# DLRM tower: the first ids and the first index come from ScalarE's queue, SyncE begins with table 0, and VectorE makes table 0's one-hots ahead of its subtraction

## The chip, the cores and the metric

One NeuronCore of a Trainium2 chip runs the whole program. The metric is the device time of one execution in microseconds, from 3 runs; lower is better.

## The reference

For 2048 samples, 27 embedding rows of 128 floats are looked up, one from each table. All pairwise dot products of a sample's 27 rows (351) and 16 dense values go through three layers (512, 256, 1).

```python
e = jnp.stack([tbl_0[ids[:, 0]], tbl_1[ids[:, 1]], ..., tbl_26[ids[:, 26]]], axis=1)   # 2048 x 27 x 128
z = jnp.einsum('bnd,bmd->bnm', e, e)[:, c, r]     # c, r: the strict lower triangle, 351 pairs
h = jnp.concatenate([z, dense_ctx], axis=1)       # 367 wide
h = jnp.maximum(h @ W_top1 + b_top1, 0.0)
h = jnp.maximum(h @ W_top2 + b_top2, 0.0)
y = h @ W_top3
```

Tables have 125000, 12500, 1250 or 1000 rows.

## The kernel before

**Two ways to an embedding.** The batch is cut into 8 chunks of 256 samples. Seventeen of the 27 features are gathered by row number: GpSimd issues one indirect transfer for each feature and half chunk (128 rows of 512 bytes), and TensorE transposes what comes (line 485) in five groups of 4, 4, 3, 3 and 3 features per half, into `gather_ps`. The other ten features use tables of 1000 rows. Those ten tables are loaded once, each 125 partitions x 8 rows x 128 floats, and looked up by multiplication with one-hot matrices: VectorE compares the ids of the chunk with row numbers (`make_unit`, line 742) and TensorE multiplies (line 500). So that two passes at reduced precision give the full value, each table is split: ScalarE copies it into `table_hi` (line 699), VectorE subtracts that from the table into `table_lo` (line 749), and every one-hot is multiplied with both.

**Units and their buffers.** A unit is two of a table's eight row positions: two VectorE comparisons, four TensorE matmuls; four units make a table, 40 a chunk. One-hots lie in a ring of four buffers (`one_hot0` to `one_hot3`), so VectorE can make unit u only when TensorE has done unit u - 4 (`unit_free`). `ids_all0` to `ids_all4` hold the chunk's ids, two tables in each, spread to all 128 partitions by the transfer (256 KB). `index0` and `index1` hold the row numbers for the gathers (27 KB for a chunk).

**The start.** Tables come through four staging places that lie in `emb1`; `stage(k % 4)` is free for table k when ScalarE and VectorE have both read table k - 4. The first layer's weights w1 lie there too and are split in the same way (lines 708 and 781), between tables 1 and 2. In `first_order` TensorE does the 40 units of chunk 0 with the five gather groups of its first half mixed in at fixed places: group 0 behind unit 4, group 1 behind unit 9, group 2 behind unit 15, group 3 behind unit 21, group 4 behind unit 26. Each engine has an instruction stream of its own, which it runs in order and which semaphores alone hold to the others. So a TensorE that stands for a gather group doesn't go on with units whose one-hots are ready.

**The steady part.** After that a fixed order of units, gathers, pair products (line 517) and layers (535, 547, 555) fills TensorE, with chunk c+1's lookups beside chunk c's products.

**Who issues what.** SyncE issues nearly all plain loads and stores, GpSimd the gathers, ScalarE only the outputs y and part of the last chunk's transfers. All of a queue's transfers are issued in the order of its program:

```python
            load_index(0, 0)
            load_table(0)
            load_ids(0, 0)
            load_table(1)
```

(SyncE; w1 follows, then tables 2 and 3 with the next ids, then `load_index(1, 1)`, and from table 4 on each waits for its staging place.) GpSimd waits for `index_ready[0]` before its first gather. VectorE's part:

```python
                table_low(k)
                for u in range(k * UNITS_PER_TABLE, (k + 1) * UNITS_PER_TABLE):
                    make_unit(0, u)
```

Of the kernel before, what the change touches and what calls it, by code (L numbers as in the profile page):

```python
# [14 lines left out]
P = 128  # L15
# [142 lines left out]
def dlrm_tower(nc, dense_t, ids, lookup_ids, tables, w1, b1, w2, b2, w3, y_out):  # L158
# [6 lines left out]
    with ExitStack() as ctx:  # L165
# [140 lines left out]
        def load_pairs(engine, p, k, to, ready):  # L306
# [7 lines left out]
            src = bass.AP(x_dram.tensor, base, runs + [[1, CHUNK]])  # L314
            engine.dma_start(to.z[row:row + n * rows_in_run, tile, :], src).then_inc(ready, 16)

        block = ctx.enter_context(nc.Block())

        @block.sync
        def _(sp):  # L320
            for h in range(HALVES):
                sp.sem_inc(x_written[h], DMA_FREE)
            sp.sem_inc(z_ready, DMA_FREE)

            def load_index(c, p):
                sp.dma_start(index[p][:, :, :].rearrange("p h f -> p (h f)"), ids[bass.ds(c * P, P), :]).then_inc(index_ready[p], 16)

            def load_ids(c, part):
                src = lookup_ids[bass.ds(c, 1), part, :].rearrange("c b -> (c b)")
                sp.dma_start(ids_all[part][:, :, :].rearrange("p k b -> p (k b)"), src.partition_broadcast(P)  # L330
                             ).then_inc(ids_ready[part], 16)

            def load_table(k):
                src = tables[LOOKUP[k]].rearrange("(p r) d -> p (r d)", r=PART_ROWS)
                for part in (slice(0, EVEN_PARTS), slice(EVEN_PARTS, LOOKUP_PARTS)):
                    sp.dma_start(stage(k % STAGES)[part, :], src[part, :]).then_inc(stage_in[k % STAGES], 16)  # L336

            def prefetch_ids(c, part):

                sp.wait_ge(unit_ready, (c - 1) * N_UNITS + (part + 1) * UNITS_PER_PART)  # L340
                settle(sp)
                load_ids(c, part)

            def prefetch_index(c, p):

                sp.wait_ge(transposed, (c - 1) * N_GATHERS + ROWS_FREE)
                settle(sp)
                load_index(c, p)

            def load_dense(c, to, ready):  # L350
                sp.dma_start(to.z[PAIR_ROWS:K_ROWS[0], 0, :],
                             dense_t[0:DENSE_ROWS[0], bass.ds(c * CHUNK, CHUNK)]).then_inc(ready, 16)
                sp.dma_start(to.z[PAIR_ROWS:K_ROWS[1], 1, :],
                             dense_t[DENSE_ROWS[0]:DENSE, bass.ds(c * CHUNK, CHUNK)]).then_inc(ready, 16)

            def load_z(c, p):

                sp.wait_ge(l3_full, c + L3_FREE)
                settle(sp)
                load_dense(c, usual, z_ready)  # L360
                for h in range(HALVES):
                    sp.wait_ge(x_written[h], (c + 1) * X_WRITES + DMA_FREE)
                settle(sp)
                for k in range(len(PAIR_RUNS)):
                    load_pairs(sp, p, k, usual, z_ready)

            def store_grams(c, p, h, samples=range(GROUP)):

                sp.wait_ge(gram_out, c * N_GRAMS + (h + 1) * HALF_GRAMS + GRAM_FREE)
                settle(sp)  # L370
                for s in samples:
                    store_sample(sp, p, h, s)

            load_index(0, 0)
            load_table(0)
            load_ids(0, 0)
            load_table(1)
            k0 = 0
            for k in range(K_TILES):
                for part in (slice(0, W1_EVEN), slice(W1_EVEN, K_ROWS[k])):  # L380
                    sp.dma_start(w1_sb[part, k, :], w1[k0 + part.start:k0 + part.stop, :]).then_inc(w1_in, 16)  # L381
                k0 += K_ROWS[k]
            for k in range(2, STAGES):
                load_table(k)
                load_ids(0, k - 1)
            load_index(1, 1)
            for k in range(STAGES, N_LOOKUP):

                sp.wait_ge(table_hi_ready, k - STAGES + 1)
                sp.wait_ge(table_lo_ready, k - STAGES + 1)  # L390
                load_table(k)
                if k - 1 < ID_PARTS:
                    load_ids(0, k - 1)
            for part in range(ID_PARTS):
                prefetch_ids(1, part)
            sp.dma_start(w2_sb[:, :, :], w2.rearrange("(k p) o -> p k o", p=P)).then_inc(weights_in, 16)
            sp.dma_start(w3_sb[:, :], w3).then_inc(weights_in, 16)
            sp.dma_start(b1_sb[:, :], b1).then_inc(weights_in, 16)
            sp.dma_start(b2_sb[:, :], b2).then_inc(weights_in, 16)

            sp.wait_ge(z_cleared, 1)

            def next_chunk(c, p):
                prefetch_index(c + 2, p)
                for part in range(LATE_PART - 1):
                    prefetch_ids(c + 2, part)
                store_grams(c, p, 0)
                prefetch_ids(c + 2, LATE_PART - 1)

            def step(c, p):  # L410
                store_grams(c - 1, 1 - p, 1)
                for part in range(LATE_PART, ID_PARTS):
                    prefetch_ids(c + 1, part)
                load_z(c - 1, 1 - p)

                sp.wait_ge(z_ready, (c - 1) * Z_READS + DMA_FREE)
                next_chunk(c, p)

            next_chunk(0, 0)
            with sp.Fori(0, N_CHUNKS // 2 - 1) as i:  # L420
                step(i * 2 + 1, 1)
                step(i * 2 + 2, 0)
            last = N_CHUNKS - 1
            store_grams(last - 1, 0, 1)
            load_dense(last, final, final_z_ready)
            load_z(last - 1, 0)

            sp.wait_ge(z_ready, (last - 1) * Z_READS + DMA_FREE)
            store_grams(last, 1, 0)
            store_grams(last, 1, 1, SP_SAMPLES)  # L430
            for h in range(HALVES):
                sp.wait_ge(x_written[h], N_CHUNKS * X_WRITES + DMA_FREE)
            for k in SP_RUNS:
                load_pairs(sp, 1, k, final, final_z_ready)

            for part in range(LATE_PART):
                sp.wait_ge(ids_ready[part], (N_CHUNKS + 1) * 16)
            sp.wait_ge(index_ready[N_CHUNKS % 2], (N_CHUNKS // 2 + 1) * 16)
            sp.wait_ge(y_stored, 16 * N_CHUNKS + DMA_FREE)
# [155 lines left out]
        def _(act):  # L595
# [2 lines left out]
            act.sem_inc(gram_out, GRAM_FREE)  # L598
            act.sem_inc(y_ready, 1)
            act.sem_inc(y_stored, DMA_FREE)  # L600

            def copy_gather(c, p, k):
                h, g = divmod(k, len(SLOTS))
# [126 lines left out]
        def _(dve):  # L730
            def make_unit(c, u):

                k, part = divmod(u, UNITS_PER_TABLE)
                if u % UNITS_PER_PART == 0:

                    dve.wait_ge(ids_ready[u // UNITS_PER_PART], (c + 1) * 16)

                dve.wait_ge(unit_free, c * N_UNITS + u + 1)
                table_ids = ids_all[u // UNITS_PER_PART][0:LOOKUP_PARTS, k % TABLES_PER_PART, :]
                for r in range(UNIT_ROWS):  # L740
                    row = part * UNIT_ROWS + r
                    last = nc.vector.tensor_scalar(one_hot[u % UNIT_RING][:, r, :], table_ids,  # L742
                                                   row_number[0:LOOKUP_PARTS, row:row + 1], None, ALU.is_equal)
                last.then_inc(unit_ready, 1)

            def table_low(k):

                dve.wait_ge(table_hi_ready, k + 1)
                nc.vector.tensor_tensor(table_lo[:, k, :, :].rearrange("p r d -> p (r d)"), stage(k % STAGES),  # L749
                                        table_hi[:, k, :, :].rearrange("p r d -> p (r d)").bitcast(fp32),  # L750
                                        ALU.subtract).then_inc(table_lo_ready, 1)
# [24 lines left out]
            for k in range(N_LOOKUP):  # L776
                if k == TABLES_AHEAD:

                    dve.wait_ge(w1_hi_ready, 1)
                    for n in range(K_TILES):  # L780
                        last = nc.vector.tensor_tensor(w1_lo[0:K_ROWS[n], n, :], w1_sb[0:K_ROWS[n], n, :],  # L781
                                                       w1_hi[0:K_ROWS[n], n, :].bitcast(fp32), ALU.subtract)
                    last.then_inc(w1_split, 1)
                table_low(k)
                for u in range(k * UNITS_PER_TABLE, (k + 1) * UNITS_PER_TABLE):
                    make_unit(0, u)

            for u in range(UNIT_RING):
                make_unit(1, u)
# [58 lines left out]
```

## Time and profile before

| | us |
|---|---|
| median of 3 runs | 390.89 |
| lowest, highest | 389.17, 391.58 |
| profiled execution | 388.71 |
| its span, first to last instruction | 386.9 |
| TensorE busy (matmul) | 361.5 (93%) |
| GpSimd busy | 262.1 (68%) |
| VectorE busy | 230.2 (59%) |
| ScalarE busy | 179.5 (46%) |

The profiled execution is one run of its own, 2.18 us below the median; 1.8 us of it lie outside the span. Times inside the trace count from the span's start. Busy shares are averages over a start, in which tables come in, and a long steady part. "PE" is TensorE's matmuls, "DVE" VectorE, "ACT" ScalarE, "POOL" GpSimd, "SPq" the issuing of transfers on SyncE; a transfer's row there is the time of the issue alone, and the same holds for GpSimd's DMA_INDIRECT rows.

### The profile page before, as it was taken

The page shows a single profiled execution, that of the slowest core. Times are in us where ns is not written, and L with a number is a line of the kernel's source. Part 1 is how long each engine was busy: PE and PEld are TensorE (multiplying, and loading weights), DVE is VectorE, ACT ScalarE, POOL GpSimd, SP SyncE. Part 2 cuts the span into 40 slices and gives each one's busy share as a digit, 9 for nine tenths or more (in the row PEclk, how much of TensorE's full clock was granted, in tenths as well). Part 3 has the DMA queues.
Part 4 walks back from the last instruction along what each step waited for, and adds up shares of the span by engine and source line. Part 5 has one row for each costly group of instructions (what it writes and reads, how often), then busy time and mean ns, then how long its engine had stood idle before and what let it go on. Part 6 is the DMA issues. An engine that isn't in the chain of part 4 may idle for free.

```text
span 386.9 us, 9249 instructions
## 1 busy us (share of the span) xinstructions
PE 361.5 (93%) x3024; PEld 345.0 (89%) x3024; DVE 230.2 (59%) x687; ACT 179.5 (46%) x382; POOL 262.1 (68%) x279
## 2 busy tenths in 40 slices
PE   0686799999999999999999999999999999998977
PEld 1685699999999999989999999989999999977965
DVE  3799987688752777448762786448762676431010
ACT  2444245554463445434463445434463445437523
POOL 5777747777777777777777777777777777772000
PEclk9879999999999999999999999999999999999989
DMA  7999542844365317432275317532265316423210
GB/s 178 254 258 236 158 117 57 200 96 117 94 159 120 92 53 183 112 85 85 79 171 119 93 51 173 116 89 80 86 168 115 93 50 181 109 68 82 45 37 1
DMA packets 68557, 45.08 MB, mean 117 GB/s; under 512 B 53478, under 2 KB 56934, under 8 KB 68535
## 3 DMA queue, kind: packets, MB, share of 16 engines
q1 hardware_dynamic: 58237, 26.65, 29.0%
q0 software_dynamic: 8704, 17.84, 17.5%
q10 hardware_dynamic: 1594, 0.31, 0.4%
q8 instruction: 12, 0.20, 0.2%
q14 instruction: 10, 0.08, 0.1%
HBM read 39.02 MB, written 5.76 MB: 116 GB/s over the span
## 4 chain that ended last, share of the span: by engine, by line
PE 85%; DMA 5%; DVE 4%; ACT 2%; SPq 1%; issue 1%; ACTq 0%
PE lookup_ps L500 35%; PE gram_ps L517 25%; PE layer_ps L535 9%; PE gather_ps L485 7%; PE layer_ps L547 7%; DMA emb<-tbl 3%; DMA emb<-w 2%; DVE one_hot L742 2%; PE layer_ps L555 2%; DVE table_lo L749 1%; SPq L381 1%; SPq L336 1%; ACT w_hi L708 0%; DVE w_lo L781 0%; ACT z_hi L623 0%
## 5 line engine op out<-in xcount | busy, mean ns | idle before, releaser
L455 POOL DMA_INDIRECT rows<-tbl,index x272 | 261.3, 961 | 88.5 <-issue 77.8
L742 DVE TENSOR_SCALAR one_hot<-ids_all,row_number 125x256 fp32r<-125x256 int32 x648 | 207.8, 380 | 104.1 <-PE lookup_ps L500 100.4
L500 PE MATMUL lookup_ps<-one_hot,table_hi 125*128 125x256 f32 x640 | 178.8, 310 | 17.1 <-DVE one_hot L742 17.1
L500 PE MATMUL lookup_ps<-one_hot,table_lo 125*128 125x256 f32 x640 | 162.0, 283 | 0.0
L500 PEld LDWEIGHTS lookup_ps<-one_hot,table_hi 125*128 125x128 f32 x640 | 122.9, 192 | 23.1 <-issue 17.4
L500 PEld LDWEIGHTS lookup_ps<-one_hot,table_lo 125*128 125x128 f32 x640 | 123.4, 193 | 0.2
L517 PE MATMUL gram_ps<-emb 128*104 128x108 f32 x1024 | 114.4, 256 | 1.6 <-issue 0.8
L517 PEld LDWEIGHTS gram_ps<-emb 128*104 128x104 f32 x1024 | 106.5, 169 | 2.3 <-ACT emb L609 1.0
L291 ACT COPY gram<-gram_ps 104x432 f32<-104x432 f32 x128 | 66.5, 519 | 86.5 <-PE gram_ps L517 83.0
L609 ACT ACTIVATE emb<-gather_ps 128x384 f32<-128x384 f32 (+1 forms) x80 | 42.7, 534 | 21.5 <-PE gather_ps L485 18.7
L485 PE MATMUL gather_ps<-identity,rows 128*128 128x128 f32 x272 | 43.2, 274 | 2.6 <-DMA rows<-tbl,index 2.0
L615 ACT ACTIVATE emb<-lookup_ps 128x256 f32<-128x256 f32 x80 | 30.6, 382 | 19.6 <-PE lookup_ps L500 19.6
L485 PEld LDWEIGHTS gather_ps<-identity,rows 128*128 128x128 f32 x272 | 31.9, 142 | 3.2 <-DMA rows<-tbl,index 2.2
L535 PE MATMUL layer_ps<-z_hi,w_hi 128*128 128x256 f32 (+2 forms) x96 | 28.1, 293 | 1.9 <-DVE z_lo L756 1.9
L535 PE MATMUL layer_ps<-z_hi,w_lo 128*128 128x256 f32 (+2 forms) x96 | 27.9, 290 | 0.0
L535 PE MATMUL layer_ps<-z_lo,w_hi 128*128 128x256 f32 (+2 forms) x96 | 27.8, 290 | 0.0
L535 PEld LDWEIGHTS layer_ps<-z_hi,w_hi 128*128 128x128 f32 (+2 forms) x96 | 19.1, 199 | 2.4 <-issue 2.4
L547 PE MATMUL layer_ps<-z,w_sb 128*128 128x256 f32 x84 | 20.7, 380 | 0.1
L646 ACT ACTIVATE z<-layer_ps,b_sb 128x256 f32<-128x256 f32 x21 | 9.2, 472 | 23.7 <-PE layer_ps L535 22.4
L699 ACT ACTIVATE table_hi<-emb 125x1024 fp32r<-125x1024 f32 x10 | 10.6, 1059 | 18.6 <-DMA emb<-tbl 18.6
L535 PEld LDWEIGHTS layer_ps<-z_lo,w_hi 128*128 128x128 f32 (+2 forms) x96 | 19.2, 200 | 0.0
L535 PEld LDWEIGHTS layer_ps<-z_hi,w_lo 128*128 128x128 f32 (+2 forms) x96 | 19.0, 198 | 0.0
(35 smaller groups left out, 101.7 us busy)
## 6 DMA issues: line engine op xcount, KB each, us to landing
ids_all<-lookup_ids SPq DMA_DIRECT2D x44, 256.0 KB
gram_dram<-gram SPq DMA_DIRECT2D x62, 87.8 KB
emb<-tbl SPq DMA_DIRECT2D x10, 448.0 KB
rows<-tbl,index POOLq DMA_INDIRECT x272
z<-gram_dram SPq DMA_DIRECT2D x14, 117.0 KB
z<-gram_dram SPq DMA_DIRECT2D x7, 91.0 KB
emb<-w SPq DMA_DIRECT2D x3, 192.0 KB
emb<-tbl SPq DMA_DIRECT2D x10, 52.0 KB
```

The source lines that it names most:

```text
L291: nc.scalar.copy(gram[h][:, :, :, t:t + T_PER_BANK], src).then_inc(gram_out, 1)
L455: pool.indirect_dma_start(rows[g][:, j * DIM:(j + 1) * DIM], None, tables[f], bass.IndirectOffsetOnAxis(index[p][:, h, f:f + 1], 0)).then_ ...
L485: last = nc.tensor.transpose(gather_ps[k % GATHER_BANKS][:, j * P:(j + 1) * P], rows[g][:, j * DIM:(j + 1) * DIM], identity[:, :])
L500: last = nc.tensor.matmul(lookup_ps[k % LOOKUP_BANKS], table[:, k, row, :], one_hot[u % UNIT_RING][:, r, :], start=(row == 0 and table is ...
L517: last = nc.tensor.matmul(gram_ps[b % GRAM_BANKS][0:FIRST_COLS, t * COLS:(t + 1) * COLS], group[:, 0:FIRST_COLS], group, start=True, stop= ...
L535: last = nc.tensor.matmul(layer_ps[bank][:, j * CHUNK:(j + 1) * CHUNK], w_half[0:K_ROWS[k], k, o * P:(o + 1) * P], z_half[0:K_ROWS[k], k, ...
L547: last = nc.tensor.matmul(layer_ps[o][:, 0:CHUNK], w2_sb[:, k, o * P:(o + 1) * P], to.h1[k], start=(k == 0), stop=(k == o1_tiles - 1))
L609: nc.scalar.activation(dst, src, ACT.Copy).then_inc(gather_out, 1)
L615: nc.scalar.activation(emb[p][:, :, len(GATHER) + k, :], src, ACT.Copy).then_inc(lookup_out, 1)
L646: last = nc.scalar.activation(to.h1[o], layer_ps[bank][:, j * CHUNK:(j + 1) * CHUNK], ACT.Relu, bias=b1_sb[:, o:o + 1])
L699: nc.scalar.activation(table_hi[:, k, :, :].rearrange("p r d -> p (r d)"), stage(k % STAGES), ACT.Copy).then_inc(table_hi_ready, 1)
L742: last = nc.vector.tensor_scalar(one_hot[u % UNIT_RING][:, r, :], table_ids, row_number[0:LOOKUP_PARTS, row:row + 1], None, ALU.is_equal)
```

## The change

Two helpers, `load_index` and `load_ids`, take the engine that issues. SyncE no longer loads the first index and the first ids; ScalarE issues both at the head of its stream, ids first. VectorE makes the four units of table 0 first and subtracts table 0 behind them; the other tables keep their order.

```diff
@@ def load_index, load_ids: moved out of block.sync, the engine is a parameter @@
+        def load_index(engine, c, p):
+            engine.dma_start(index[p][:, :, :].rearrange("p h f -> p (h f)"), ids[bass.ds(c * P, P), :]
+                             ).then_inc(index_ready[p], 16)
+
+        def load_ids(engine, c, part):
+            src = lookup_ids[bass.ds(c, 1), part, :].rearrange("c b -> (c b)")
+            engine.dma_start(ids_all[part][:, :, :].rearrange("p k b -> p (k b)"), src.partition_broadcast(P)
+                             ).then_inc(ids_ready[part], 16)
...
@@ block.sync @@
-            load_index(0, 0)
             load_table(0)
-            load_ids(0, 0)
             load_table(1)
...
@@ block.scalar @@
             act.sem_inc(y_stored, DMA_FREE)
+            load_ids(act, 0, 0)
+            load_index(act, 0, 0)
...
@@ block.vector @@
-                table_low(k)
+                if k > 0:
+                    table_low(k)
                 for u in range(k * UNITS_PER_TABLE, (k + 1) * UNITS_PER_TABLE):
                     make_unit(0, u)
+                if k == 0:
+
+                    table_low(k)
```

On SyncE, the head of its program before. `tbl_4` and `tbl_5` are the inputs of tables 0 and 1; a table goes in two transfers.

```order
L326 DMA index0<-ids 128x54
L336 DMA emb1<-tbl_4 112x1024
L336 DMA emb1<-tbl_4 13x1024
L330 DMA ids_all0<-lookup_ids 128x512
L336 DMA emb1<-tbl_5 112x1024
L336 DMA emb1<-tbl_5 13x1024
```

And after:

```order
L337 DMA emb1<-tbl_4 112x1024
L337 DMA emb1<-tbl_4 13x1024
L337 DMA emb1<-tbl_5 112x1024
L337 DMA emb1<-tbl_5 13x1024
L380 DMA emb1<-w1 96x512
```

Index and ids are gone from between the tables; everything behind moved up by two issues.

On ScalarE, before, from its first instruction to the copies of w1:

```order
L699 ACT_TABLE_LOAD
L699 ACTIVATE table_hi<-emb1 125x1024 x2
L708 ACTIVATE w1_hi<-emb1 128x512
L708 ACTIVATE w1_hi<-emb1 122x512
L708 ACTIVATE w1_hi<-emb1 117x512
```

And after:

```order
L323 DMA ids_all0<-lookup_ids 128x512
L318 DMA index0<-ids 128x54
L700 ACT_TABLE_LOAD
L700 ACTIVATE table_hi<-emb1 125x1024 x2
L709 ACTIVATE w1_hi<-emb1 128x512
L709 ACTIVATE w1_hi<-emb1 122x512
L709 ACTIVATE w1_hi<-emb1 117x512
```

Two transfers now stand ahead of the table load and of the first copy.

On VectorE, before, from the constants to table 1's first one-hots:

```order
L773 CAST row_number<-row_number_int 128x8
L749 TENSOR_TENSOR table_lo<-emb1,table_hi 125x1024
L742 TENSOR_SCALAR one_hot0<-ids_all0,row_number 125x256 x2
L742 TENSOR_SCALAR one_hot1<-ids_all0,row_number 125x256 x2
L742 TENSOR_SCALAR one_hot2<-ids_all0,row_number 125x256 x2
L742 TENSOR_SCALAR one_hot3<-ids_all0,row_number 125x256 x2
L749 TENSOR_TENSOR table_lo<-emb1,table_hi 125x1024
L742 TENSOR_SCALAR one_hot0<-ids_all0,row_number 125x256 x2
```

And after:

```order
L774 CAST row_number<-row_number_int 128x8
L743 TENSOR_SCALAR one_hot0<-ids_all0,row_number 125x256 x2
L743 TENSOR_SCALAR one_hot1<-ids_all0,row_number 125x256 x2
L743 TENSOR_SCALAR one_hot2<-ids_all0,row_number 125x256 x2
L743 TENSOR_SCALAR one_hot3<-ids_all0,row_number 125x256 x2
L750 TENSOR_TENSOR table_lo<-emb1,table_hi 125x1024 x2
L743 TENSOR_SCALAR one_hot0<-ids_all0,row_number 125x256 x2
```

Table 0's eight comparisons now stand ahead of both subtractions, which follow one another (`x2`).

## Rows read from the trace of the kernel before

**Rows 1.** the chain of waits, first 70 us: start us, us, what
```profile
6.15 8.27 DMA emb<-w
...
19.61 12.54 DMA emb<-tbl
...
44.42 1.18 DVE table_lo L749
...
46.33 1.89 PE lookup_ps L500 x12
```

**Rows 2.** stretches: busy us by engine, granted clock (PEclk), DMA share, GB/s
```profile
2.00:4.00 2.00, 0.00 (x0) 0.00 (x0) 0.00 (x0) 0.40 (x1) 0.17 (x1) 1.00 0.75 202
4.00:6.00 2.00, 0.00 (x0) 0.00 (x0) 0.00 (x0) 0.34 (x1) 1.70 (x2) 1.00 1.01 195
6.00:8.00 2.00, 0.00 (x0) 0.00 (x0) 1.18 (x2) 0.71 (x1) 1.39 (x3) 1.00 0.98 276
8.00:16.40 8.40, 5.25 (x26) 4.81 (x27) 6.41 (x19) 2.73 (x4) 6.56 (x7) 1.00 1.06 249
16.50:23.20 6.70, 5.53 (x27) 5.26 (x26) 6.70 (x15) 3.56 (x6) 5.18 (x6) 0.50 1.05 253
23.20:36.00 12.80, 9.34 (x66) 8.12 (x66) 12.30 (x32) 5.23 (x10) 9.75 (x11) 1.00 1.04 249
46.40:386.90 340.50, 334.14 (x2863) 320.80 (x2863) 192.38 (x598) 161.03 (x354) 228.49 (x240) 0.99 0.41 102
```

**Rows 3.** VectorE in time: start us, us, operation [idle before it]
```profile
17.96 1.22 DVE L749 TENSOR_TENSOR table_lo<-emb,table_hi 125x1024 fp32r<-125x1024 f32 x1
19.09 2.52 DVE L742 TENSOR_SCALAR one_hot<-ids_all,row_number 125x256 fp32r<-125x256 int32 x8
...
22.73 2.63 DVE L742 TENSOR_SCALAR one_hot<-ids_all,row_number 125x256 fp32r<-125x256 int32 x8
...
29.40 1.22 DVE L749 TENSOR_TENSOR table_lo<-emb,table_hi 125x1024 fp32r<-125x1024 f32 x1 [0.29 <-ACT table_hi L699]
...
33.26 1.22 DVE L749 TENSOR_TENSOR table_lo<-emb,table_hi 125x1024 fp32r<-125x1024 f32 x1 [0.20 <-ACT table_hi L699]
```

**Rows 4.** TensorE in time, 8 to 22 us
```profile
8.72 0.55 PE L500 MATMUL lookup_ps<-one_hot,table_hi 125*128 125x256 f32 x1 [8.72 <-DVE one_hot L742]
...
15.67 0.66 PE L485 MATMUL gather_ps<-identity,rows 128*128 128x128 f32 x4 [1.97 <-DMA rows<-tbl,index]
...
16.76 0.42 PE L500 MATMUL lookup_ps<-one_hot,table_hi 125*128 125x256 f32 x1
...
18.26 0.42 PE L500 MATMUL lookup_ps<-one_hot,table_lo 125*128 125x256 f32 x1
...
21.69 1.05 PE L485 MATMUL gather_ps<-identity,rows 128*128 128x128 f32 x4
```

**Rows 5.** SyncE's queue in time, its first three issues
```profile
0.95 0.42 SPq L326 DMA_DIRECT2D index<-ids  x1
1.42 0.91 SPq L336 DMA_DIRECT2D emb<-tbl  x2
2.37 0.36 SPq L330 DMA_DIRECT2D ids_all<-lookup_ids  x1
```

**Rows 6.** ScalarE in time, its first two operations
```profile
1.11 1.28 ACT L699 ACT_TABLE_LOAD   x1 [1.11 <-PEq L826]
5.66 1.06 ACT L699 ACTIVATE table_hi<-emb 125x1024 fp32r<-125x1024 f32 x1 [3.26 <-DMA emb<-tbl]
```

**Rows 7.** GpSimd in time: its first, fourth, eighth and 35th gather
```profile
3.83 1.10 POOL L455 DMA_INDIRECT rows<-tbl,index  x1 [2.24 <-issue]
...
7.72 1.15 POOL L455 DMA_INDIRECT rows<-tbl,index  x1 [0.30 <-issue]
...
13.40 0.94 POOL L455 DMA_INDIRECT rows<-tbl,index  x1 [0.31 <-issue]
...
51.78 0.94 POOL L455 DMA_INDIRECT rows<-tbl,index  x1 [4.00 <-PE gather_ps L485]
```

More of the change, by code:

```diff
@@ L323, in _ @@
             sp.sem_inc(z_ready, DMA_FREE)
[L325 to L331, printed above, removed]
             def load_table(k):
@@ L341, in prefetch_ids @@
                 settle(sp)
-                load_ids(c, part)
+                load_ids(sp, c, part)
             def prefetch_index(c, p):
@@ L347, in prefetch_index @@
                 settle(sp)
-                load_index(c, p)
+                load_index(sp, c, p)
             def load_dense(c, to, ready):
@@ L384, in _ @@
                 load_table(k)
-                load_ids(0, k - 1)
-            load_index(1, 1)
+                load_ids(sp, 0, k - 1)
+            load_index(sp, 1, 1)
             for k in range(STAGES, N_LOOKUP):
@@ L392, in _ @@
                 if k - 1 < ID_PARTS:
-                    load_ids(0, k - 1)
+                    load_ids(sp, 0, k - 1)
             for part in range(ID_PARTS):
```

## The prediction

> **What bounds the kernel now.** I read the chain of waits first. Its last part begins at 46.33 us with TensorE's lookups [rows 1]; in the 340.5 us from there to the end TensorE is busy 334.14 us, at a granted clock of 0.99 [rows 2]. The change touches nothing there, so all that it can do is move the moment at which that stretch begins. Ahead of it the reader is to see three things that take turns. First the transfer of w1, from 6.15 to 14.42 us; then the transfer of a table, 19.61 to 32.15 us, that VectorE takes at 33.26; then VectorE alone, table by table, to 45.60 us [rows 1, 3]. Next the stretches: from 4 us to 36 us the 16 DMA engines are busy without a gap (shares of 1.01, 0.98, 1.06, 1.05 and 1.04) [rows 2]. So the order in which bytes are asked for decides what comes early, and whatever is asked for first pushes something else back. Then VectorE's own rows: one table costs it 1.22 us of subtraction and 2.52 us of one-hots, and from 17.96 us on it idles only twice before its last table, 0.29 us at 29.40 and 0.20 us at 33.26 [rows 3]. Last the rows of TensorE and GpSimd: the first four transposes of gathered rows start at 15.67 us, 1.97 us after TensorE had nothing else that its order lets it do, ended by the landing of the gathers [rows 4].
>
> **The change part by part.**
>
> *SyncE begins with table 0.* The index load held its queue from 0.95 to 1.42 us, the ids load 0.36 us from 2.37 [rows 5]. Table 0 is now issued 0.47 us earlier, and table 1 and w1 0.47 + 0.40 = 0.87 us earlier (0.36 and the gap behind it). DMA engines move the same bytes, and are full from 4 us on, so of the 0.87 only the earlier beginning of the flow counts: w1 and each table land about 0.47 us earlier. Taken alone, both transfers of the chain, and so the end, move by -0.47 us.
>
> *First ids and first index from ScalarE's queue.* ScalarE's first work is a table load at 1.11 us, and it waits 3.26 us until table 0 is there at 5.66 [rows 6]. Two issues of about 0.4 us (SyncE's rows) and a later table load end at some 3.2 us: hidden, with 2.4 us to spare. The cost is another: GpSimd can gather nothing before index0 has landed. Today the index is the first load of all, asked for at 0.95, and the first gather is issued at 3.83 [rows 5, 7]. Now it is asked for at about 1.11 + 0.4 = 1.5 us, behind 256 KB of ids on its own queue and beside 500 KB of table 0. No row shows a load in that position, so it is bounded. Below: if it took the 2.88 us from issue to first gather that it takes today, the first gather would come at 4.4 us, 0.6 us later. Above: if table 1 also passes it, 27 + 500 + 256 + 500 KB = 1283 KB (1314 thousand bytes) lie before it. Summing the rates from 2 us on (202, 195 and 276 GB/s over 2 us each) gives 404, 794 and 1346 thousand bytes at 4, 6 and 8 us [rows 2]; 1314 is reached at 7.9. In between: index, table 0 and ids are 783 KB, 802 thousand bytes, reached at 6.0 us, and 0.47 us earlier with the new start: 5.6. Index and table 0, 540 thousand bytes, are reached at 4.7 us today and ScalarE gets table 0 at 5.66, so the slowest engine and the receipt add 1.0: the index is there at 6.6 us. GpSimd needs something before its first issue; today it is at most 1.8 us (no bytes are counted before 2 us), and I take 0.7. That gives 7.3 us, **3.5 us later than today**. The upper bound becomes 7.9 - 0.5 + 1.0 + 0.7 = 9.1 us, 5.3 us later. I take 3.5: two queues fed within half a microsecond of each other share the engines, and these are the bytes queued by then.
>
> *What hangs on the gathers.* From GpSimd's first gather to TensorE's first transpose pass 15.67 - 3.83 = 11.84 us, of which 6.80 lie behind the end of the fourth issue (7.72 + 1.15 = 8.87) [rows 4, 7]: with the DMA engines full, a gather takes that long. So transposes start at 15.67 + 3.5 = 19.2 us. Queued behind them on TensorE, in its fixed order, are units 5, 6 and 7, whose one-hots are made by then. Today unit 6 begins at 16.76 and unit 7's last matmul, the eighth from there, 1.50 us later at 18.26: 0.21 each, four to a unit, so the three buffers are free at 16.8, 17.6 and 18.5 [rows 4]; 3.5 us later is 20.3, 21.1 and 22.0. VectorE has four one-hot buffers: units 9, 10 and 11 wait for just these. They end at 20.9, 21.7 and 22.6 us, where table 2's end at 19.09 + 2.52 = 21.61 today [rows 3]: **+1.0 us**. TensorE does units 8 and 9 from 22.0 to 23.7 us and then wants the second group. Its fourth gather ends its issue at 13.40 + 0.94 = 14.34 [rows 7]; with 6.80 behind it the rows are there at 21.1, just ahead of the transposes at 21.69 [rows 4], and 3.5 us later at 24.6. Four transposes at the low clock take 0.8, units 10 and 11 0.85 each: free at 26.3 and 27.1. VectorE's units 14 and 15 wait for them and end at 26.9 and 27.7 us, where table 3's end at 22.73 + 2.63 = 25.36 today: **+2.4 us**. The third group is wanted at about 28.5; its last gather is three issues further, 1.30 us each ((7.72 - 3.83) / 3), so it lands at 14.34 + 3.9 + 6.80 + 3.5 = 28.5: even, and later groups have more room.
>
> *What is given back.* The tables land earlier, by the 0.47 and by the gathers that now stand back (3.5 us at one 64 KB gather in 1.25 us are 0.18 MB, 0.7 us at the 253 GB/s of rows 2), so the two waits of VectorE, 0.29 + 0.20 = 0.49 us, go. Net 2.4 - 0.5 = **+1.9 us** when TensorE's last stretch begins. The -0.47 of the first part isn't added: w1's earlier landing frees VectorE at about 16.9 instead of 17.96 [rows 3], and it then stands idle for the buffers.
>
> *The clock.* After the idle time ahead of 15.67 us TensorE ran from 16.5 to 23.2 us at a granted 0.50, the 1.2 GHz level, its matmuls 0.21 us apart [rows 2, 4]; I have used that pace, since the idle time ahead of the transposes is now longer. At the other level (half of that, 0.11 apart) the same sum gives units 10 and 11 free at 25.4 and 25.9, table 3's one-hots at 26.7, +1.3 and net +0.8 us.
>
> *Table 0's one-hots ahead of its subtraction.* Now the one-hots take 2.52 us as soon as ids0 is there (about 6 us) and the subtraction 1.2 behind them. If the ids come by 5.7, TensorE starts up to 1 us ahead of today's 8.72 [rows 4]; if at 7, the subtraction ends at 10.7 and it starts 2 us later. Both are covered: the next thing on TensorE is table 1's unit 4, and behind it it stands for the gathers until 15.67. I count nothing; uncovered it would be up to 1 us either way.
>
> *GpSimd further on.* It stands 4.00 us for TensorE at 51.78 [rows 7]; a delay of 3.5 us fits into that.
>
> The sum: 388.71 us for the profiled execution (span 386.9) becomes 390.6; on the median of 390.89, 2.18 above it, **392.8 us**.
>
> **The rivals.** *Index in time, only the issue time saved.* In the sum above each microsecond of the index's delay counts in full, so at 3.5 - 1.9 = 1.6 us of delay nothing is lost; with less, the buffers are free in time and the -0.47 stays, -0.5 us: 390.4. For it: the index is only 27 KB and on a queue of its own engine. Against it: the 6.80 us of a 64 KB gather, which also has a queue of its own [rows 4, 7]. The Trainium skill (DMA: Bandwidth & Descriptors, Issuing engines are not separate DMA queues) says that issuing from several engines only saves the time of initiating, since all run on the same 16 engines; by that rule alone this case is the result, 390.4. The trace agrees on the shared engines: both kinds of queue together keep them at 1.05 from 16.5 to 23.2 us [rows 2].
>
> *It cancels.* The index comes about 2 us later, and what the buffers cost is what the earlier tables return: 390.9, within 0.3.
>
> *Much later.* Table 1 passes the index (5.3 us), and every step above grows by 1.8: +3.7; with the low clock lasting beyond 27 us some 0.7 more: 394.6 to 395.3, slower by 1%. For it: a saturated start. It decides from an index 5.5 us later than today.
>
> *The change doesn't do what it says.* ScalarE's two loads are first in its order, nothing waits ahead of them, so no more than 1 in 50.
>
> **How the numbers follow.** 1% is 3.9 us, about what a measurement of this kernel can tell from no change. Chances: forecast (index 2.5 to 4.8 us later, 391.4 to 394.1) 0.58; index in time 0.20; cancels 0.11; much later 0.09; other 0.02. The range holds the forecast, the cancelling case, most of the first rival and the lower part of "much later": 390.0 to 394.9. Faster by over 1% needs 3.9 us where the first part offers 0.5: 0.01. Slower by over 1%: 0.08. Within 1%: 0.91. The sign is fairly firm: 0.7 for slower.
>
> **What would show it.** GpSimd's first gather at about 7.3 us (4.4 in the rival); TensorE's first transposes at 19.2, ended by the gathers' landing, with 5 us or more idle ahead of them; VectorE idle for TensorE ahead of one-hots near 20 and 25 us, a wait that today's profile doesn't have; w1 landing at about 13.3 instead of 14.42; table 9's subtraction ending at 47.5 instead of 45.60; TensorE's last stretch unchanged in length. The forecast is wrong if the gathers, being issued later, take clearly less than 6.80 us to land, if the index slips past table 0, or if the clock is granted in full from 19 us on.

## The result: 0.6% slower, by a late index

| | before | changed |
|---|---|---|
| median, us | 389.84 (26 runs) | 392.03 (26 runs) |
| lowest, highest | 387.20, 391.58 | 390.15, 393.61 |
| profiled execution, its span | 388.71, 386.9 | 391.02, 389.2 |

The ratio of changed to before is 1.0059, with a 95% interval of 1.0042 to 1.0076: 2.3 us, plus or minus 0.7. The forecast was +1.9 us (392.8 from the first three runs' median of 390.89); from 26 runs that median is 389.84, so the changed time itself came out at 392.0.

**Two queues at the head.** In the changed kernel, ScalarE's queue and engine in time (start us, us, operation):

```profile
1.11 0.39 ACTq L323 DMA_DIRECT2D ids_all<-lookup_ids  x1
1.53 0.45 ACTq L318 DMA_DIRECT2D index<-ids  x1
2.02 1.28 ACT L700 ACT_TABLE_LOAD   x1 [2.02 <-issue]
7.00 1.06 ACT L700 ACTIVATE table_hi<-emb 125x1024 fp32r<-125x1024 f32 x1 [3.71 <-DMA emb<-tbl]
...
12.19 1.67 ACT L709 ACTIVATE w_hi<-emb 128x512 fp32r<-128x512 f32 x3 [1.88 <-DMA emb<-w]
```

and SyncE's first issue and GpSimd's first, fourth, eighth and 35th gather:

```profile
0.94 1.68 SPq L337 DMA_DIRECT2D emb<-tbl  x4
```

```profile
8.34 1.18 POOL L454 DMA_INDIRECT rows<-tbl,index  x1 [6.76 <-issue]
...
12.69 0.99 POOL L454 DMA_INDIRECT rows<-tbl,index  x1 [0.31 <-issue]
...
18.01 0.94 POOL L454 DMA_INDIRECT rows<-tbl,index  x1 [0.30 <-issue]
...
54.92 0.94 POOL L454 DMA_INDIRECT rows<-tbl,index  x1 [2.94 <-PE gather_ps L484]
```

Table 0 is asked for at 0.94 us instead of 1.42. Yet ScalarE has it at 7.00, not 5.66 as in [rows 6]: 256 KB of ids came in beside it (in e1 below, where the same ids are asked for 0.43 us later, it is 5.37). w1 is there at 12.19, 2.2 us earlier than the 14.42 of [rows 1]. The index is asked for at 1.53 us, and the first gather, at 3.83 in [rows 7], is issued at 8.34.

**What hangs on it.** The chain of waits of the changed kernel (start us, us, what), to set beside [rows 1]:

```profile
1.53 5.70 DMA index<-ids
...
12.69 8.00 DMA rows<-tbl,index
20.73 1.11 PE gather_ps L484 x4
21.85 2.57 PE lookup_ps L499 x12
24.45 0.62 DVE one_hot L743 x2
...
47.35 1.19 DVE table_lo L750
...
49.27 4.41 PE lookup_ps L499 x28
```

In [rows 1] the early chain ran over the transfers of w1 and of a table. Now it runs over the index (1.53 + 5.70 = 7.23 us), GpSimd's issues and the gathers' landing (20.69 us), and then over TensorE's units into VectorE. TensorE in time, for [rows 4]:

```profile
10.42 0.55 PE L499 MATMUL lookup_ps<-one_hot,table_hi 125*128 125x256 f32 x1 [10.42 <-ACT table_hi L700]
...
20.73 1.11 PE L484 MATMUL gather_ps<-identity,rows 128*128 128x128 f32 x4 [5.71 <-DMA rows<-tbl,index]
21.50 0.56 PE L499 MATMUL lookup_ps<-one_hot,table_hi 125*128 125x256 f32 x1
...
23.99 0.41 PE L499 MATMUL lookup_ps<-one_hot,table_lo 125*128 125x256 f32 x1
...
25.97 0.66 PE L484 MATMUL gather_ps<-identity,rows 128*128 128x128 f32 x4
26.38 0.36 PE L499 MATMUL lookup_ps<-one_hot,table_hi 125*128 125x256 f32 x1
```

It stands 5.71 us for the first group of gathers where it stood 1.97. The second group, at 25.97, has no wait ahead of it. VectorE in time, for [rows 3]:

```profile
6.89 2.19 DVE L743 TENSOR_SCALAR one_hot<-ids_all,row_number 125x256 fp32r<-125x256 int32 x8 [5.19 <-issue]
...
16.77 1.25 DVE L750 TENSOR_TENSOR table_lo<-emb,table_hi 125x1024 fp32r<-125x1024 f32 x1
17.94 0.66 DVE L743 TENSOR_SCALAR one_hot<-ids_all,row_number 125x256 fp32r<-125x256 int32 x2
22.74 0.62 DVE L743 TENSOR_SCALAR one_hot<-ids_all,row_number 125x256 fp32r<-125x256 int32 x2 [4.14 <-PE lookup_ps L499]
23.59 1.47 DVE L743 TENSOR_SCALAR one_hot<-ids_all,row_number 125x256 fp32r<-125x256 int32 x4 [0.24 <-PE lookup_ps L499]
...
26.11 2.52 DVE L743 TENSOR_SCALAR one_hot<-ids_all,row_number 125x256 fp32r<-125x256 int32 x8
...
47.28 1.27 DVE L750 TENSOR_TENSOR table_lo<-emb,table_hi 125x1024 fp32r<-125x1024 f32 x1
```

The 4.14 us ahead of 22.74 are the ring of four buffers. Unit 8 was made at 17.94, and unit 9 had to wait for unit 5, which lay behind the gathers on TensorE. Table 2's one-hots end at 23.59 + 1.47 = 25.06 us (21.61 in [rows 3]), table 3's at 28.63 (25.36), table 9's subtraction at 48.55 (45.60). VectorE never idles between table 2's one-hots and there, so what it lost at 22.7 is kept, less the 0.49 us of waits for tables that are gone.

The same stretches as [rows 2], the last one now from 49.3 us (busy us by engine, granted clock, DMA share, GB/s):

```profile
2.00:4.00 2.00, 0.00 (x0) 0.00 (x0) 0.00 (x0) 1.28 (x1) 0.00 (x0) 1.00 0.91 235
4.00:6.00 2.00, 0.00 (x0) 0.00 (x0) 0.00 (x0) 0.00 (x0) 0.00 (x0) 1.00 0.92 181
6.00:8.00 2.00, 0.00 (x0) 0.00 (x0) 1.11 (x5) 0.99 (x1) 0.00 (x0) 1.00 1.05 306
...
16.50:23.20 6.70, 2.47 (x12) 2.47 (x13) 2.56 (x6) 1.31 (x2) 4.92 (x6) 0.68 1.05 253
...
49.30:389.20 339.90, 333.13 (x2863) 319.45 (x2863) 190.45 (x598) 161.07 (x354) 229.28 (x241) 1.00 0.41 102
```

TensorE is busy 2.47 us of the 6.70 from 16.5, against 5.53. The last stretch begins 2.94 us later than in [rows 1] (49.27 against 46.33) and takes 339.9 us instead of 340.6. More than that last difference is one row of before, near its end, in which the clock was granted at its lower level (0.50) for 3.4 us, which cost some 1.7 us; the changed kernel's profile has no such row:

```profile
374.90:378.30 3.40, 3.40 (x18) 3.40 (x18) 0.00 (x0) 0.84 (x2) 0.00 (x0) 0.50 0.00 0
```

So but for the clock the changed kernel's last stretch would be about 1 us longer than that of before. 0.39 us of it are TensorE's wait for gathers at 111.60 us; the rest is unexplained.

Such profiles are single executions. The kernel with VectorE's new order alone, whose queues are those of before, began its last stretch at 48.19 us in its profile and was no slower in twelve runs. e2 began it at 48.15 us and was no slower either. So a start in one profile is good to about 2 us (that of before is an early one), and a verdict on less than that rests on the timed runs.

### The profile page after: what moved, and what is told of

It reads as the page before. It is cut to its first block, busy times and chain, and to the rows that moved or that the text cites. A ratio compares the mean times of both kernels' runs of the same rounds, so it can differ in the third digit from the quotient of the medians.

```text
span 389.2 us, 9248 instructions
## 1 busy us (share of the span) xinstructions
PE 360.2 (93%) x3024; PEld 343.6 (88%) x3024; DVE 228.4 (59%) x687; ACT 179.5 (46%) x382; POOL 261.6 (67%) x279
## 4 chain that ended last, share of the span: by engine, by line
PE 83%; DVE 6%; DMA 5%; issue 2%; ACT 1%; POOL 1%; ACTq 0%; POOLq 0%
PE lookup_ps L499 35%; PE gram_ps L516 24%; PE layer_ps L534 9%; PE gather_ps L484 7%; PE layer_ps L546 7%; DVE one_hot L743 4%; DMA rows<-tbl,index 3%; DVE table_lo L750 2%; PE layer_ps L554 2%; DMA index<-ids 1%; POOL rows L454 1%; ACT z_hi L624 0%; ACT emb L610 0%; ACT emb L647 0%; ACT z L647 0%
## 5 line engine op out<-in xcount | busy, mean ns | idle before, releaser
L499 PE MATMUL lookup_ps<-one_hot,table_hi 125*128 125x256 f32 x640 | 178.8, 309 | 16.5 <-ACT table_hi L700 11.5
L534 PE MATMUL layer_ps<-z_hi,w_lo 128*128 128x256 f32 (+2 forms) x96 | 27.1, 283 | 0.0
L546 PE MATMUL layer_ps<-z,w_sb 128*128 128x256 f32 x84 | 20.7, 380 | 0.1
L534 PEld LDWEIGHTS layer_ps<-z_hi,w_hi 128*128 128x128 f32 (+2 forms) x96 | 18.3, 191 | 2.4 <-issue 2.4
L647 ACT ACTIVATE z<-layer_ps,b_sb 128x256 f32<-128x256 f32 x21 | 9.2, 472 | 23.7 <-PE layer_ps L534 22.4
L534 PEld LDWEIGHTS layer_ps<-z_lo,w_hi 128*128 128x128 f32 (+2 forms) x96 | 18.4, 192 | 0.0
L546 PEld LDWEIGHTS layer_ps<-z,w_sb 128*128 128x128 f32 x84 | 15.3, 190 | 2.3 <-ACT h_rest L647 0.5
```

Of the source, the lines that this page charges most:

```text
L499: last = nc.tensor.matmul(lookup_ps[k % LOOKUP_BANKS], table[:, k, row, :], one_hot[u % UNIT_RING][:, r, :], start=(row == 0 and table is ...
L534: last = nc.tensor.matmul(layer_ps[bank][:, j * CHUNK:(j + 1) * CHUNK], w_half[0:K_ROWS[k], k, o * P:(o + 1) * P], z_half[0:K_ROWS[k], k, ...
L546: last = nc.tensor.matmul(layer_ps[o][:, 0:CHUNK], w2_sb[:, k, o * P:(o + 1) * P], to.h1[k], start=(k == 0), stop=(k == o1_tiles - 1))
L647: last = nc.scalar.activation(to.h1[o], layer_ps[bank][:, j * CHUNK:(j + 1) * CHUNK], ACT.Relu, bias=b1_sb[:, o:o + 1])
```

## Experiments

Twelve kernels, each timed 12 times beside the kernel before. The three columns of times are of one profiled execution each: first gather issued, first transposes on TensorE, begin of the last stretch.

| kernel | first gather | first transposes | last stretch | ratio to before, 95% interval |
|---|---|---|---|---|
| before | 3.83 | 15.67 | 46.33 | 1 |
| changed | 8.34 | 20.73 | 49.27 | 1.0059 (1.0042 to 1.0076) |
| e1 index first on ScalarE | 6.17 | 17.77 | 48.54 | 0.9996 (0.9965 to 1.0026) |
| e2 index back on SyncE | 3.84 | 15.88 | 48.15 | 1.0005 (0.9976 to 1.0035) |
| e3 VectorE's order alone | 3.75 | 15.82 | 48.19 | 1.0011 (0.9980 to 1.0041) |
| e4 index late alone | 7.27 | 21.11 | 49.38 | 1.0040 (1.0011 to 1.0068) |
| e5 changed, gathers later | 8.41 | 22.96 | 44.88 | 0.9968 (0.9944 to 0.9991) |
| e6 before, gathers later | 3.90 | 24.21 | 47.42 | 1.0007 (0.9982 to 1.0033) |
| e7 only the index on ScalarE | 6.31 | 18.46 | 47.10 | 1.0001 (0.9975 to 1.0027) |
| e8 e1, gathers later | 6.23 | 24.04 | 45.52 | 0.9982 (0.9960 to 1.0004) |
| e9 changed, VectorE's old order | 8.29 | 21.62 | 50.10 | 1.0075 (1.0049 to 1.0100) |
| e10 index on GpSimd's queue | 6.78 | 20.43 | 49.28 | 1.0032 (1.0005 to 1.0058) |
| e11 e10, gathers later | 6.75 | 23.54 | 46.93 | 0.9984 (0.9961 to 1.0007) |
| e12 e1, gathers half as far back | 6.35 | 19.73 | 45.41 | 0.9979 (0.9952 to 1.0006) |

The theory: the late index costs, through GpSimd, TensorE's fixed order and VectorE's ring. Its rivals: that table 0 shares its time with ids from a second queue, or that VectorE's new order costs.

### Which part of the change: e1 to e4, e9

```diff
 e1, from the changed kernel
-            load_ids(act, 0, 0)
-            load_index(act, 0, 0)
+            load_index(act, 0, 0)
+            load_ids(act, 0, 0)
 e2, from the changed kernel
+            load_index(sp, 0, 0)
             load_table(0)
...
-            load_index(act, 0, 0)
 e3, from the kernel before: VectorE's part of the change, nothing else
 e4, from the kernel before
-            load_index(0, 0)
             load_table(0)
             load_ids(0, 0)
+            load_index(0, 0)
 e9, from the changed kernel: VectorE's part undone
```

> The changed kernel with ScalarE's two loads swapped: index first, ids behind it. My theory (the index is late because it stands behind 256 KB of ids and beside table 0, and the gathers, TensorE's fixed order and VectorE's ring hand that on): first gather at 4 to 5.5 us instead of 8.34, TensorE's idle time ahead of its first transposes back to 2 to 3 us, ratio to before 0.997 to 1.002. Rival 'two queues' (ids from a second queue delay table 0, 7.00 instead of 5.66 us, and that is the loss): stays at about 1.006. Rival 'VectorE's order': stays at about 1.006.

> The changed kernel with the index back at the head of SyncE's queue; ids from ScalarE and VectorE's new order stay. My theory: first gather at 3.8 us, ratio 0.998 to 1.001. Rivals 'two queues' and 'VectorE's order': about 1.006.

> The kernel before with VectorE's new order for table 0 alone. My theory: TensorE starts later than 8.72 us (ids land after table 0 in the one queue, so the subtraction moves back by up to 2.5 us), all of it hidden behind the gathers' landing: ratio 0.999 to 1.001. Rival 'VectorE's order': 1.003 to 1.006.

> The kernel before with the first index load moved behind table 0 and the first ids in SyncE's own queue; no second queue, VectorE's order of before. My theory: first gather at 8 to 9.5 us, TensorE stands 5 to 7 us ahead of its first transposes, VectorE waits 4 us or more for buffers near 18 to 23 us, ratio 1.005 to 1.010. Rivals 'two queues' and 'VectorE's order': 0.999 to 1.001.

> The changed kernel with VectorE's order for table 0 as before (subtraction, then one-hots); the two loads stay on ScalarE's queue. My theory: the order counts nothing beside a late index: first gather at 8 to 8.5 us, ratio to before 1.004 to 1.007. Rival 'VectorE's order does part of the harm': 1.001 to 1.003.

Undoing the index's place, in either way, removes the loss (e1, e2); putting the index late into the kernel before, in one queue and with nothing else changed, brings most of it (e4: 1.0040 of 1.0059, with wide intervals). VectorE's order alone changes nothing that can be told (e3), and undoing it in the changed kernel doesn't help (e9; its interval runs up to 1.0100, so the order may even save a little there, which 1.0059 against 1.0075 doesn't decide). e9's ratio lies just above the 1.004 to 1.007 that I expected.

e4 in the trace, first GpSimd, then TensorE, then VectorE:

```profile
7.27 1.72 POOL L455 DMA_INDIRECT rows<-tbl,index  x1 [5.69 <-issue]
```

```profile
21.11 1.11 PE L485 MATMUL gather_ps<-identity,rows 128*128 128x128 f32 x4 [7.76 <-DMA rows<-tbl,index]
...
26.38 0.66 PE L485 MATMUL gather_ps<-identity,rows 128*128 128x128 f32 x4 [0.92 <-DMA rows<-tbl,index]
```

```profile
23.11 0.62 DVE L742 TENSOR_SCALAR one_hot<-ids_all,row_number 125x256 fp32r<-125x256 int32 x2 [5.62 <-PE lookup_ps L500]
```

The same marks as in the changed kernel: 7.76 us of TensorE ahead of the transposes, 5.62 us of VectorE for a buffer, with table 0 at its old place. I had expected more of e4: a first gather at 8 to 9.5 us, where it came at 7.27, and a ratio of 1.005 to 1.010. The index of e4 is asked for 0.74 us later than in the changed kernel, behind the same table 0 and ids, and yet it is there 1.1 us earlier (6.16 against 7.23 us). What differs is that in e4 all stand in one queue, with table 1 behind the index, while in the changed kernel table 1 is asked for on SyncE's queue 0.3 us behind the index; no run parts the two. e2 answers the first rival the other way round: there table 0 is later still, and the kernel is no slower. ScalarE in e2:

```profile
8.53 1.06 ACT L700 ACTIVATE table_hi<-emb 125x1024 fp32r<-125x1024 f32 x1 [5.71 <-DMA emb<-tbl]
```

ScalarE in e4 shows the other side of late gathers. SyncE issues w1 at 3.67 us there, as before (3.69), and w1 is there at 12.22 us, not 14.44:

```profile
12.22 1.67 ACT L708 ACTIVATE w_hi<-emb 128x512 fp32r<-128x512 f32 x3 [2.50 <-DMA emb<-w]
```

So the earlier w1 doesn't need the earlier issue, which points to the gathers: they start 3.4 us later and leave the DMA engines to w1. How much they give is less sure, since e3 and e6, with the queues and the first gather of before, have w1 at 13.50 and 13.62 us.

e1 missed its expectation in one point: the index at the head of ScalarE's queue gave a first gather at 6.17 us, not 4 to 5.5. That is 2.3 us later than before, and still no loss in the timed runs.

### How the lateness is handed on: e5, e6, e8

```diff
 e5, from the changed kernel; e6, from the kernel before; e8, from e1
-    ... spread(gathers_of(0, 0), 0.05, 0.75))
+    ... spread(gathers_of(0, 0), 0.25, 0.95))
```

> The changed kernel with the five gather groups of chunk 0's first half placed later in TensorE's and ScalarE's common order (behind units 12, 17, 23, 29 and 34 instead of 4, 9, 15, 21 and 26). My theory (the late gathers cost only because TensorE stands for them with units 5 to 7 queued behind, and VectorE's ring with them): the index is as late as in the changed kernel (first gather 8 to 8.5 us), but VectorE no longer waits 4 us for buffers, table 9's subtraction ends at 44 to 46 us instead of 48.5, ratio to before 0.995 to 0.999. Rival 'late gathers crowd the DMA engines later on' or 'GpSimd is the bound': stays at 1.004 to 1.006.

> The kernel before with the same later places of the gather groups. My theory: VectorE hardly waits for TensorE there today, its chain hangs on w1's and the tables' landing, so little changes: ratio 0.998 to 1.001. Rival 'the fixed order costs even without a late index': 0.994 to 0.997.

> The changed kernel with the index ahead of the ids on ScalarE's queue and the gather groups at the later places. My theory: no wait of VectorE for TensorE and none of TensorE for gathers, the start is set by the landing of w1 and the tables and by VectorE; table 9's subtraction ends at 44 to 46 us; ratio to before 0.995 to 0.999, and no better than the changed kernel with later gathers alone, since the index's lateness is then covered. If the index's lateness costs in another way too, this one is 0.002 or more below that one.

e5 leaves the index as late as in the changed kernel and only stops TensorE from standing for it (ScalarE's copies of the gathered rows move too, as both engines follow one order). GpSimd and TensorE in e5:

```profile
8.41 1.15 POOL L454 DMA_INDIRECT rows<-tbl,index  x1 [6.83 <-issue]
```

```profile
22.96 0.60 PE L484 MATMUL gather_ps<-identity,rows 128*128 128x128 f32 x4
...
44.88 0.36 PE L499 MATMUL lookup_ps<-one_hot,table_hi 125*128 125x256 f32 x1 [1.04 <-DVE one_hot L743]
```

The transposes at 22.96 us have no wait ahead of them, and table 9's subtraction starts at 42.89 us (47.28 in the changed kernel). The ratio goes from 1.0059 to 0.9968. So the lateness by itself, and any crowding of the DMA engines later on, was not the cost. It takes both: take away the lateness (all of it in e2, half in e1) or TensorE's early place for the gathers (e5), and the loss is gone. The same edit on the kernel before does nothing (e6, 1.0007), as VectorE hardly waits for TensorE there. With e6 beside e5 one sees the other half: the 0.4% between their ratios, some 1.5 us, goes with an earlier w1 and earlier tables once TensorE no longer stands in their way. In the profiles w1 is there at 12.00 us in e5 and at 13.62 in e6, and VectorE waits for each of tables 2 to 6 in e6 (2.50 us in all) and for none of them in e5. The two kernels differ in the whole change, so this is read from the traces and not tested alone.

e5's profile begins its last stretch 4.4 us earlier than the changed kernel's but ends only 1.2 us earlier. TensorE's waits in e5 from 50 us on (us in total, times, longest):

```profile
PE gather_ps L484 <- DMA rows<-tbl,index: 1.8, 2, 1.6
```

1.8 us of them are gathers, near 108 us: GpSimd, which starts at 8.41 us and is busy all the time, comes late to the second chunk. In the changed kernel that was 0.4 us, in e8 0.2. That is where a late index can cost even with the order mended; the timed runs don't show it, as e8, with the earlier index, is no better than e5 (0.9982 against 0.9968). The rest of the 3.2 us is nearly all the clock: e5's profile has a row at the lower level near its end, as before's has, of some 3.4 us, and the changed kernel's has none.

```profile
376.00:379.00 3.00, 3.00 (x16) 3.00 (x16) 0.00 (x0) 0.64 (x2) 0.00 (x0) 0.50 0.00 0
```

### Other ways for the index: e7, e10 to e12

```diff
 e7, from the changed kernel: ids back between tables 0 and 1 on SyncE, VectorE's part undone
 e10, from e7: load_index(act, 0, 0) gone; at the head of GpSimd's program
+            pool.dma_start(index[0][:, :, :].rearrange("p h f -> p (h f)"), ids[bass.ds(0, P), :]).then_inc(index_first, 16)
...
+            pool.wait_ge(index_first, 16)
+            pool.sem_inc(index_ready[0], 16)
 e11, from e10
-    ... spread(gathers_of(0, 0), 0.05, 0.75))
+    ... spread(gathers_of(0, 0), 0.25, 0.95))
 e12, from e1
-    ... spread(gathers_of(0, 0), 0.05, 0.75))
+    ... spread(gathers_of(0, 0), 0.15, 0.85))
```

> Only the index load goes to ScalarE's queue, SyncE begins with table 0, then ids, table 1; VectorE's order is that of before. My theory: first gather at 4.5 to 6.2 us, as with the index first on ScalarE's queue; everything else lands up to 0.5 us earlier; ratio 0.997 to 1.001. Rival 'a second queue's small load always waits for the tables queued beside it': first gather at 8 us or later, 1.004 or more.

> The kernel before with the first index loaded from GpSimd's own queue, at the head of its program (with a semaphore of its own), so that SyncE begins with table 0; ids and VectorE's order stay. My theory: a queue that holds nothing else and is fed before the tables' bytes flow gets the index through, first gather at 4 to 5.5 us, ratio 0.997 to 1.000. Rival 'beside table 0 any second queue waits for it': first gather at 6 us or later, ratio 1.000 to 1.003.

> The same with the gather groups at the later places (behind units 12, 17, 23, 29 and 34). My theory: the start hangs on w1 and VectorE alone, and GpSimd is early enough that TensorE never waits for gathers in chunks 1 and 2 (it did, 1.8 us near 108 us, in the changed kernel with later gathers): ratio to before 0.993 to 0.997, the best of all. Rival: early gathers take the DMA engines' time from the tables, VectorE waits for tables as before: 0.998 to 1.000.

> The changed kernel with the index ahead of the ids on ScalarE's queue and the gather groups half as far back (behind units 8, 13, 19, 25 and 30). My theory: this is late enough for gathers that start at 6.2 us; table 9's subtraction ends at 44.5 to 46 us, ratio to before 0.995 to 0.998, as with the places further back. Rival: TensorE still waits 1 us or more for the first group, ratio 0.999 to 1.001.

e10 was meant as the way out and wasn't. GpSimd in e10, then TensorE:

```profile
1.30 0.72 POOL L460 DMA_DIRECT2D index<-ids  x1 [0.84 <-POOLq L830]
...
6.78 1.75 POOL L456 DMA_INDIRECT rows<-tbl,index  x1 [3.89 <-issue]
```

```profile
20.43 1.11 PE L489 MATMUL gather_ps<-identity,rows 128*128 128x128 f32 x4 [6.97 <-DMA rows<-tbl,index]
```

Issued at 1.30 us on a queue that holds nothing else, the index lets the first gather go at 6.78: 5.5 us, where the head of SyncE's queue takes 2.9 (0.95 to 3.83, rows 5 and 7). From the head of ScalarE's queue it is 5.1 (e1: 1.11 to 6.17). My expectation missed and its rival held (6 us or later; the ratio, 1.0032, is just above its range): beside a table that another queue began first, even 27 KB at the head of its own queue wait. The late index isn't all of e10's 20.43 us. Its fourth gather ends its issue at 12.41 us, so the rows took 8.0 us from there, against 6.8 before. e7, which differs in the queue and the semaphore of the index alone and has its first gather at 6.31 us (my range ended at 6.2), starts its transposes at 18.46, 7.2 us behind its fourth gather. Why the gathers are slower in e10 is open.

With the gathers later, e8, e11 and e12 all come out 0.2% below before, none of them clear of 1. e8 and e12 lie in the ranges that I gave; e11 is not the best of all as I expected, and its rival (0.998 to 1.000) held. VectorE in e11, where it waits for a table again:

```profile
25.40 1.22 DVE L753 TENSOR_TENSOR table_lo<-emb,table_hi 125x1024 fp32r<-125x1024 f32 x1 [1.08 <-ACT table_hi L703]
...
29.77 1.22 DVE L753 TENSOR_TENSOR table_lo<-emb,table_hi 125x1024 fp32r<-125x1024 f32 x1 [0.71 <-ACT table_hi L703]
```

e12 needs the smallest shift. VectorE and TensorE in e12:

```profile
43.41 1.27 DVE L750 TENSOR_TENSOR table_lo<-emb,table_hi 125x1024 fp32r<-125x1024 f32 x1
```

```profile
19.73 0.60 PE L484 MATMUL gather_ps<-identity,rows 128*128 128x128 f32 x4
...
45.41 0.36 PE L499 MATMUL lookup_ps<-one_hot,table_hi 125*128 125x256 f32 x1 [1.12 <-DVE one_hot L743]
```

Its profile has the shortest span of all (385.0 us), and its median is 388.29 beside 389.19 of before. The one version that is measured faster than both kernels is e5, 388.77 beside 389.78. Whether e5, e8, e11 and e12 differ at all stays open: their intervals overlap nearly whole.

## Why the prediction was right

By its own steps:

- **The last stretch only moves.** Right to about 1 us: 339.9 against 340.6 us, of which the clock row of before made 1.7; the 1 us left is 0.4 for gathers and a rest with no cause shown.
- **GpSimd further on.** I had let the delay vanish in its wait of 4.00 us. It still waits 2.94 us at its 35th gather, but TensorE then stands 0.39 us for gathers at 111.60, which it didn't before.
- **Tables and w1 earlier by 0.47 us.** The issue was. The size was off: w1 landed 2.2 us earlier, 1.1 more than the 13.3 us that I forecast. The likely reason is that the gathers stayed away until 8.34 us, so their bytes weren't beside w1's: in e4 w1 comes as early with its issue unmoved. The sizes don't go together closely, as e1, with gathers from 6.17 us, has w1 at 12.25.
- **The index 3.5 us late.** It was 4.5: landed at 7.23 us instead of 6.6, and GpSimd took 1.1 us to its first issue instead of 0.7. The way (bytes queued by then, at the measured rates, plus the tail of the slowest engine) came within 0.6 us of the landing, and in e4, with the same bytes in one queue, as near from the other side (6.16); the rival with 0.6 us of lateness had a chance of 0.2 and was out.
- **Gathers take 6.80 us from issue to landing.** 20.73 - (12.69 + 0.99) = 7.05. Near enough here, but not a constant: it is 8.0 in e10.
- **First group, +1.0 us for VectorE.** It was +3.45 (25.06 against 21.61), and this step is the mis-sized term. Of the difference of 2.45, 1.0 is the later index, 0.55 the longer way of the gathers (12.39 us from the first issue, not 11.84), and most of the rest, 0.67, the clock: from the start of the transposes to unit 7's last matmul are 3.26 us (20.73 to 23.99), where they were 2.59 (15.67 to 18.26). TensorE came out of its idle time at the slow pace at once (the four transposes busy 1.11 us, 0.66 in [rows 4]), while I had carried over the faster first microsecond of the trace before. The last 0.2 are that unit's end, which I had put 0.21 us behind the start of its last matmul; the chain of waits has it 0.43 behind.
- **Second group, another +1.4 us.** It didn't happen. With TensorE held up by the first group that much longer, the second group's rows were there when it came (25.97 us, no wait). VectorE's waits near 25 us, which I had named as a mark, are absent; table 3's one-hots end 3.3 us late, not 2.4. The two errors have opposite signs, and the second follows from the first: I had TensorE ready for the second group at 23.7 us, ahead of its rows, and it came 2.3 us later than that and found them there.
- **0.49 us given back by the tables.** Both waits of VectorE are gone, and table 9's subtraction ends 2.95 us late, forecast 1.9. In the changed kernel VectorE came 3.3 us later to these tables, so the waits would have gone anyway. That the tables do land earlier, e5 shows: VectorE takes these two at 27.91 and 31.66 us without a wait, where it had waited until 29.40 and 33.26.
- **VectorE's order and ScalarE's issues cost nothing.** Right for the order, as far as e3 and e9 can tell; ScalarE had its table load done at 3.30 us, 3.7 us ahead of table 0. TensorE's first matmul came at 10.42 instead of 8.72 us, inside what I had allowed.
- **The range of the chances.** By the sum's own rule (each microsecond of delay beyond 1.6) an index 2.5 us late gives 391.8 us; I had written 391.4. The lower end didn't come from the sum.

So the mechanism and the sign were right, in the profile +2.9 us at the start of the last stretch and +2.3 in the span, in the timed runs +2.3, for a forecast of +1.9. That the sum came closer than its terms is luck: the first group was 2.45 us short and the second 1.4 too many. And the trace I counted from began its last stretch about 2 us earlier than those of e1, e2 and e3, whose timed runs are no slower.

The rule of the Trainium skill (DMA: Bandwidth & Descriptors, Issuing engines are not separate DMA queues), that a second issuing engine only saves the time of initiating, gave 390.4. The trace agrees with its ground, the shared engines: the 0.5 us that SyncE saved were paid with a table 0 that came 1.3 us later and a first gather 4.5 us later. As a forecast of the time it missed, since here what changes place in the order of bytes matters more than the saved issues. For e1 and e7, where the index keeps the head of a queue, the same saving would be a ratio of 0.9988; they have 0.9996 and 1.0001, which can be told neither from that nor from 1.

## What to carry to other kernels

Ask of a small load what is queued ahead of it and what waits for it, not how small it is: 27 KB issued 0.6 us later let the first gather go 4.5 us later, and 1.3 us later in one queue (e4) 3.4 us later, since it is the bytes queued by then that count. Where an engine runs a fixed order, place the consumer of a late input behind the work that is ready; that alone turned this change from 0.6% slower to 0.3% faster (e5). And when two transfers feed the same moment, shift one at a time and read which wait ends last, as the second group here hid behind the first.

## What the runs showed of the hardware

- An index load of 27 KB takes 2.9 us from issue to the first gather at the head of the queue that is fed first, and 5.1 to 5.5 us at the head of another queue (ScalarE's in e1, GpSimd's in e10) beside a table that had been asked for 0.2 to 0.4 us earlier.
- With the DMA engines full, the fourth 64 KB gather takes 6.8 to 8.0 us from the end of its issue to its use, in the eight starts where TensorE stood for it: 8.87 to 15.67 us before, 13.68 to 20.73 in the changed kernel, 12.41 to 20.43 in e10. The ones that start later aren't the slower ones: 6.8 us in e9 (14.86 to 21.62).
- 256 KB of ids asked for 0.17 us behind table 0, on another queue, brought that table at 7.00 us; asked for 0.43 us later still (e1), at 5.37. The ids then came later: VectorE's first one-hots start at 8.97 instead of 6.89 us.
- TensorE's granted clock in the start: before, after 1.97 us of idle time, 0.98 from 15.6 to 16.5 us and 0.50, the 1.2 GHz level, from there to 23.2. In the changed kernel, after 5.71 us of idle time, 0.51 from 20.7 to 25.8 us and 1.00 behind it. Its lookups are 0.21 us apart until 25.7 us and 0.12 apart from 26.4 on. The first lookups of both starts are 0.21 us apart too (8.72 to 12.06 us before, 10.42 to 14.61 in the changed kernel), though the granted clock of both profiles reads 1.00 there, so in a start the pace of the rows says more than that figure.
